# A transformer's pieces in another order, and self query and key transfers as four pieces

**Trace summary.** How to read it: one execution, slowest core, us unless ns; L and a number is a source line. 1 busy time by engine, 2 the same in 40 slices (tenths; PEclk the granted TensorE clock), 3 DMA queues, 4 the chain that set the end, 5 groups by cost and what they waited for, 6 DMA issues and landing times. The chain is left out here.

```text
span 3301.3 us, 56260 instructions
## 1 busy us (share of the span) xinstructions
PE 2748.2 (83%) x15450; PEld 1230.6 (37%) x15451; DVE 2116.1 (64%) x5279; ACT 1613.9 (49%) x2817; POOL 679.8 (21%) x861
## 2 busy tenths in 40 slices
PE   5457857789889898899889898899889898897688
PEld 3235522233333333333333333333333333333266
DVE  7882356676667676677667676676667676653245
ACT  3222203455555555555555555555555555564234
POOL 3442221212212121212122121212212121210000
PEclk8778957899999999999999999999999999999689
DMA  0003121212122212212122212212121212200000
GB/s 31 0 0 125 61 70 40 62 52 56 30 66 59 65 36 56 66 48 66 37 66 56 55 47 58 66 47 61 38 70 54 53 43 61 66 18 17 20 19 23
DMA packets 82598, 162.00 MB, mean 49 GB/s; under 512 B 28374, under 2 KB 69170, under 8 KB 76754
## 3 DMA queue, kind: packets, MB, share of 16 engines
q1 hardware_dynamic: 81298, 156.49, 17.1%
q0 software_dynamic: 1024, 2.10, 0.2%
HBM read 119.95 MB, written 36.25 MB: 47 GB/s over the span
## 5 line engine op out<-in xcount | busy, mean ns | idle before, releaser
L1198 ACT ACTIVATE tf_probs<-tf_s_ps 128x512 f32<-128x512 f32 x2016 | 1133.8, 597 | 912.9 <-PE tf_s_ps L1109 814.4
L1285 DVE TENSOR_REDUCE tf_neg_maxM<-tf_m_ps 128x1 f32<-128x512 f32 x1536 | 980.4, 678 | 264.1 <-PE tf_m_ps L1081 263.9
L1109 PE MATMUL tf_s_ps<-tf_q_hat,tf_k_hat 76*128 76x512 bf16 x1536 | 608.7, 400 | 122.0 <-DMA tf_q_hat<-tf_max_partsM 101.6
L1081 PE MATMUL tf_m_ps<-tf_k_hat,tf_q_hat 73*128 73x512 bf16 x1536 | 607.5, 404 | 58.2 <-DVE tf_neg_maxM L1285 30.2
L1293 DVE TENSOR_REDUCE tf_neg_maxC<-tf_m_ps 128x3 f32<-128x480 f32 (+2 forms) x552 | 317.4, 612 | 259.4 <-PE tf_m_ps L1092 259.3
L1135 PE MATMUL tf_o_ps<-tf_probs,tf_v_aug 128*9 128x512 f32 x3072 | 406.3, 601 | 0.0
L1081 PEld LDWEIGHTS tf_m_ps<-tf_k_hat,tf_q_hat 73*128 73x128 bf16 x1536 | 153.0, 100 | 571.9 <-DVE tf_neg_maxM L1285 398.3
L1092 PE MATMUL tf_m_ps<-tf_ck_hat,tf_cq_hat 73*128 73x160 bf16 x1536 | 205.6, 244 | 123.9 <-DMA tf_cq_hat<-tf_cq_rows 101.6
L1109 PEld LDWEIGHTS tf_s_ps<-tf_q_hat,tf_k_hat 76*128 76x128 bf16 x1536 | 154.0, 101 | 292.0 <-ACT tf_probs L1198 116.7
L1092 PEld LDWEIGHTS tf_m_ps<-tf_ck_hat,tf_cq_hat 73*128 73x128 bf16 x1536 | 119.2, 101 | 336.5 <-issue 164.5
L848 POOL TENSOR_TENSOR tf_roped<-tf_own,tf_partner 128x512 f32<-128x512 f32 (+1 forms) x96 | 104.2, 1085 | 528.5 <-DVE tf_partner L1268 528.5
(11 more groups left out here) (339 smaller groups left out, 3565.6 us busy)
## 6 DMA issues: line engine op xcount, KB each, us to landing
tf_q_hat<-tf_q_rows SPq DMA_DIRECT2D x24, 1152.0 KB
tf_k_hat<-tf_k_rows SPq DMA_DIRECT2D x72, 384.0 KB
tf_cq_hat<-tf_cq_rows SPq DMA_DIRECT2D x24, 1152.0 KB
tf_q_rows<-tf_parts_q SPq DMA_DIRECT2D x24, 384.0 KB, 2.6
tf_k_rows<-tf_parts_k SPq DMA_DIRECT2D x24, 384.0 KB, 2.6
tf_cq_rows<-tf_parts_cq SPq DMA_DIRECT2D x24, 384.0 KB, 2.5
tf_ck_hat<-tf_ck_rows SPq DMA_DIRECT2D x72, 120.0 KB
moe_w_in<-in_m_in_dram SPq DMA_DIRECT2D x8, 512.0 KB, 6.7
```

Of the source, the lines that this page charges most:

```text
L1081: mm(m_banks[st.bank_of("M", piece)][:, :], q_hat[b][0:ROWS_MAX, head, q * P:(q + 1) * P], k_hat[b][0:ROWS_MAX, head, :], start=True, stop ...
L1109: last = mm(out[:, :], k_hat[b][0:ROWS_ALL, head, kt * P:(kt + 1) * P], q_hat[b][0:ROWS_ALL, head, :], start=True, stop=True)
L1198: nc.scalar.activation(probs[c % PROBS][:, :], s_banks[st.bank_of("S", piece)][:, :], ACT.Exp)\
L1285: nc.vector.tensor_reduce(neg_max["M"][:, piece[2]:piece[2] + 1], m_banks[st.bank_of("M", piece)][:, :], AX.X, ALU.max, negate=True).then_ ...
```

**Starting point.**

| | us |
|---|---|
| median of 3 runs | 3305.27 (3303.38 to 3306.72) |
| the profiled execution's own time | 3303.06 |
| its span | 3301.3 |
| PE busy in the span | 2748.2 (83%) |
| DVE busy | 2116.1 (64%) |
| ACT busy | 1613.9 (49%) |
| POOL busy | 679.8 (21%) |

**Reference program.**

```python
# 6 layers, D = 128, 16 heads of 8, hidden 512
xn = _adaln(x, noise_emb, n1_w[i], n1_b[i])
q, k, v = jnp.split(xn @ qkv_w[i].T, 3, axis=-1)
q = _rope(q.reshape(B, L, H, HD)); k = _rope(k.reshape(B, L, H, HD)); v = v.reshape(B, L, H, HD)
x = x + _attn(q, k, v, src_mask).reshape(B, L, D) @ so_w[i].T          # self attention
xn = _adaln(x, noise_emb, n2_w[i], n2_b[i])
q = _rope((xn @ cq_w[i].T).reshape(B, L, H, HD))
k = _rope((context @ ck_w[i].T).reshape(B, LC, H, HD)); v = (context @ cv_w[i].T).reshape(B, LC, H, HD)
x = x + _attn(q, k, v, ctx_mask).reshape(B, L, D) @ co_w[i].T          # cross attention, 154 keys
xn = _adaln(x, noise_emb, n3_w[i], n3_b[i])
x = x + (gelu(xn @ f1_w[i].T + f1_b[i]) @ f2_w[i].T + f2_b[i])
```

**Change tried.** The slots of the plan are other ones, now given as lists, and the sending of a unit's self queries and keys, and the reading of them, are two pieces each instead of one. On SyncE the order stays: cross keys, cross queries, weights and the cross maxima's rows come before queries sent, keys sent, queries read, keys read, and the self maxima's rows after them; the weights of C now come ahead of the cross maxima's rows.

```diff
@@ -523,16 +523,36 @@
 
 
 
-MAX_SLOTS = ([c for c in range(15) for _ in range(2)] + [15, 15, 18, 19, 20, 21, 23, 25, 26]
-             + [c for c in range(28, 39) for _ in range(2)] + [39, 40, 41])
-CROSS_MAX_SLOTS = [16 + gr * 12 // 23 for gr in range(23)]
+MAX_SLOTS = [
+    0, 0, 1, 2, 2, 3, 3, 4, 4, 4, 6, 6, 8, 8, 8, 8, 9, 9, 9, 10, 10, 10, 11, 11, 12, 12, 14, 15, 15, 16,
+    16, 16, 19, 21, 24, 25, 26, 27, 28, 29, 29, 30, 31, 31, 31, 31, 32, 32, 33, 33, 33, 34, 34, 35, 35, 36,
+    36, 37, 37, 37, 39, 39, 41, 42]
+CROSS_MAX_SLOTS = [
+    16, 16, 17, 17, 17, 17, 17, 17, 18, 18, 18, 19, 20, 20, 21, 22, 23, 23, 23, 23, 24, 25, 26]
+B_SCORE_SLOTS = [
+    0, 1, 1, 1, 2, 2, 3, 4, 4, 4, 4, 4, 5, 6, 7, 8, 8, 8, 8, 9, 10, 10, 11, 11, 11, 11, 11, 11, 12, 12, 14,
+    14, 15, 15, 15, 16, 17, 18, 19, 19, 20, 21, 21, 22, 23, 23, 23, 23, 24, 24, 25, 26, 26, 27, 28, 28, 29,
+    29, 29, 30, 30, 31, 31, 32]
+D_SCORE_SLOTS = [
+    32, 33, 33, 34, 34, 35, 35, 36, 36, 37, 37, 38, 38, 38, 42, 43, 44, 45, 45, 46]
+B_PV_SLOTS = [
+    3, 5, 7, 10, 11, 13, 14, 17, 19, 20, 23, 25, 27, 30, 32, 33]
+B_COPY_SLOTS = [
+    9, 18, 26, 33]
+B_NORM_SLOTS = [
+    18, 23, 35, 37]
+D_PV_SLOTS = [
+    36, 38, 43, 46]
+D_NORM_SLOTS = [
+    42, 44, 46, 47]
 TIMES = {
-    "R": {"read": 39},
-    "C": {"attT": 0, "proj": 1, "ck": 2, "stats": 2, "ckr": 3, "apply": 4, "send_k": 4, "lnT": 5, "q": 7, "qr": 8,
-          "send_q": 8, "weights": 31, "maxT": 28, "cv": 18},
-    "E": {"attT": 9, "proj": 10, "stats": 11, "apply": 13, "lnT": 15, "bias": 16, "up0": 16, "up1": 16, "up2": 17,
-          "up3": 17, "down": 18, "weights": 22},
-    "A": {"weights": 0, "stats": 20, "apply": 22, "lnT": 24, "q": 25, "qr": 27, "k": 30, "kr": 32, "send": 36, "v": 47},
+    "R": {"read_q": 35, "read_k": 38},
+    "C": {"attT": 0, "proj": 1, "stats": 2, "ck": 3, "ckr": 4, "apply": 4, "lnT": 6, "q": 7, "qr": 7, "send_k": 10,
+          "cv": 13, "send_q": 17, "weights": 19, "maxT": 28},
+    "E": {"attT": 8, "proj": 10, "stats": 11, "apply": 11, "bias": 13, "lnT": 14, "up0": 16, "up1": 16, "up2": 17,
+          "up3": 17, "down": 18, "weights": 19},
+    "A": {"weights": 1, "stats": 19, "apply": 24, "lnT": 25, "q": 26, "qr": 28, "k": 29, "kr": 31, "send_q": 33,
+          "send_k": 34, "v": 46},
     "M": {"maxT": 43},
 }
 
@@ -542,19 +562,18 @@
     plan = [[] for _ in range(49)]
     put = lambda slot, *piece: plan[slot].append(piece)
     for c in range(B_CHUNKS):
-        put(c // 2, "B", "scores", c)
+        put(B_SCORE_SLOTS[c], "B", "scores", c)
+    for c in range(D_CHUNKS):
+        put(D_SCORE_SLOTS[c], "D", "scores", c)
+    for n in range(16):
+        put(B_PV_SLOTS[n], "B", "pv", n)
+        if n % 4 == 3:
+            put(B_COPY_SLOTS[n // 4], "B", "copy", n // 4)
+            put(B_NORM_SLOTS[n // 4], "B", "norm", n // 4)
     for g in range(HG):
-        for n, slot in enumerate((0, 0, 1, 1, 2)):
-            put(33 + 3 * g + slot, "D", "scores", 5 * g + n)
-    for n in range(16):
-        put(2 * n + 3, "B", "pv", n)
-        if n % 4 == 3:
-            put(2 * n + 4, "B", "copy", n // 4)
-            put(2 * n + 5, "B", "norm", n // 4)
-    for g in range(HG):
-        put(37 + 3 * g, "D", "pv", g)
-        put(37 + 3 * g, "D", "copy", g)
-        put(min(39 + 3 * g, 48), "D", "norm", g)
+        put(D_PV_SLOTS[g], "D", "pv", g)
+        put(D_PV_SLOTS[g], "D", "copy", g)
+        put(D_NORM_SLOTS[g], "D", "norm", g)
     for f in range(64):
         put(MAX_SLOTS[f], "M", "max", f)
     for gr in range(len(CROSS_MAX) - 1):
@@ -920,21 +939,28 @@
                              mask.rearrange("(o a) t -> o a t", o=1).broadcast_to([1, HEADS, w]))\
                     .then_inc(rows_loaded[n], 16)
 
-            def send_self(st, piece):
-                u = st.unit("A")
-                send("q", q_d, u)
-                send("k", k_d, u)
-
-            def read(st, piece):
-                u, b = st.unit("R"), st.batch("R")
+            def send_self_q(st, piece):
+                send("q", q_d, st.unit("A"))
+
+            def send_self_k(st, piece):
+                send("k", k_d, st.unit("A"))
+
+            def rows_free(st):
                 if st.l is None and st.s0 < 0:
                     sp.wait_ge(rows_set, len(ROWS_FIRST) + (0 if st.s0 == -2 else len(ROWS_LATER)))
                     sp.wait_ge(setup_done, CONSTANTS)
 
                 if st.has("B"):
                     hold(s_ready, st.at("S", ("B", "scores", B_CHUNKS - 1))[0] + 1)
-                load_q("q", q_hat[b % 2], q_d, u)
-                load_k("k", k_hat[b % 2], k_d, mask_d[b:b + 1, :], u)
+
+            def read_q(st, piece):
+                rows_free(st)
+                load_q("q", q_hat[st.batch("R") % 2], q_d, st.unit("R"))
+
+            def read_k(st, piece):
+                b = st.batch("R")
+                rows_free(st)
+                load_k("k", k_hat[b % 2], k_d, mask_d[b:b + 1, :], st.unit("R"))
 
             def cross_k(st, piece):
                 u, b = st.unit("C"), st.batch("C")
@@ -964,7 +990,8 @@
             sp.dma_start(f2_b[:, :], ins["f2_b"][0].broadcast_to([P, D])).then_inc(w_e_loaded, 16)
             loop_steps(sp, run_plan({
                 ("A", "weights"): weights, ("C", "weights"): weights, ("E", "weights"): weights,
-                ("A", "send"): send_self, ("R", "read"): read, ("C", "send_k"): cross_k, ("C", "send_q"): cross_q,
+                ("A", "send_q"): send_self_q, ("A", "send_k"): send_self_k, ("R", "read_q"): read_q,
+                ("R", "read_k"): read_k, ("C", "send_k"): cross_k, ("C", "send_q"): cross_q,
                 ("M", "maxT"): max_rows, ("C", "maxT"): max_rows}))
 
         @block.tensor
```

**Estimate beforehand.** TensorE was taken to bound the transformer; 5 to 6 us a step from the cross wait, some from the self wait, less 2 us of short waits, made net about 5 us in some 24 steps, 120 us: 3180 us, range 3085 to 3300.

**After the run.** New time over old: 0.9405, so faster.

| | before | after |
|---|---|---|
| median, us | 3305.99 | 3106.93 |
| ratio to before | 1 | 0.9405 (95% interval 0.9383 to 0.9427) |
| the profiled execution's own time, us | 3303.06 | 3117.48 |
| its span, us | 3301.3 | 3115.7 |

The kernel is 199 us faster, 6%. The forecast was 3180 us, with a range from 3085 to 3300. The profiled execution of the kernel after was the longest of its four, so the traces show 186 us of the 199.

What follows compares the result with a forecast made beforehand.

Steps and rivals of the forecast that it cites:

- The bound, and the clock behind each stall: Transformer step: TensorE busy about 95 of 105.5 us, idle mostly in two waits; a clock of 0.95 loses about 5 us.
- The cross query rows: Before the first cross maximum: 4 us more work against a 3.28 us stall; wait nearly vanishes, saving 5 to 6 us a step.
- The self maxima's rows: Before the first self score: about 1.2 us more work behind transposed self maxima against a 3.24 us stall; wait shrinks, stays.
- The new short waits: On TensorE: six scores or six cross maxima crowd one slot, paced by ScalarE or VectorE; 2 us of new short waits.
- The transfer queue: On the transfer queue nothing moves: the four pieces stand in the two's order, with no other piece between.

**Why the prediction was right in direction and too small in size.**

**The main cause** is that TensorE's two long waits in each step of the transformer went away, with the slow clock behind them. Before, a step of 106 us lost 4.0 us waiting for the cross query rows and 3.6 for the rows of the self maxima. With only these two mended in the old table, by starting the cross maxima one slot later and making the self keys up to two slots earlier and the rotated half of the self queries one, the kernel took 3103.6 us, 0.9404 of the kernel before; the full change took 3106.9, 0.9405. Taken together, the other new slots neither gave nor cost anything that could be measured.

**The bound, and the clock behind each stall: right in kind, the clock's price somewhat too high.** The prediction put the idle time in two DMA waits and added about 5 us a step for a slow clock. After the change the mean granted clock is 0.99, from 0.95. Over whole steps, a step lost 5.2 us of idle time and 3.2 us of busy time, so over a third of the gain was work that ran faster. The two levels show in matmuls of one shape: behind a stall in the kernel before, at a granted clock of 0.50 (1.2 GHz, from 1363.50 to 1365.70 us), they took 0.63 us, and at 1.00 (2.4 GHz, from 1367.05 to 1369.10 us) 0.38; 0.38 is also the median in a step without a stall after the change. The Trainium skill, "TensorE: Matmul & The Clock Gate", section "HAM oscillation — how this bites in real kernels", tells of a loop in which a wait for DMA in every turn makes every next turn start at the half clock, so that the price is paid each time. The trace agrees: of 0.95 and 0.99, the lower mean belongs to the kernel that stalls twice in every step.

**The cross query rows: right, and nearly of the right size.** The prediction counted 4 us of work newly put between the rotated cross queries and the first cross maximum, against a stall of 3.28, and expected 5 to 6 us a step, short waits elsewhere not yet taken off. Moving only the cross maxima by one slot gave 113 us, 4.7 us in each of 24 steps with the short waits that came of it, and cut that wait from 75.6 us in 19 steps to 2.6.

**The self maxima's rows: the step that failed.** The prediction said that behind the transposed self maxima come 1.2 us more work against a stall of 3.24, so that the wait would shrink but stay. It took the start of the wait to be the matmul that transposes the maxima. The runs show that it starts earlier, at the self keys: GpSimd cuts them into parts, they are sent, 2.3 MB of query and key rows are read back, and the maxima's rows land behind these. In the kernel before, the transfer queue itself waits for the last part of the keys before it can send them and issue the reads (700 to 2600 us):

```profile
SPq L64 <- POOL tf_parts_k L858: 131.4, 18, 7.8
```

Four more scores put behind the transposed maxima brought 0.22%: the score still started 19.8 us after the read of the query rows was issued, against 19.5 before (medians over 19 steps), and the idle time went to waits for ScalarE, and once to a wait with no cause in the profile, instead. Making the keys earlier, with nothing changed behind the maxima, brought 89 us, 3.7 us a step. The change does the same: by its lists, TensorE does five more self maxima, two more self scores, one more product and one more normalisation than before between the rotated keys and the first score. The wait fell from 3.6 us a step to 0.5, and the score starts a median 19.9 us after the read's issue.

The median time from the issue of the maxima's rows to their landing shows the queue at work. They are the same 16 KB each, first in the kernel before, then with four more scores behind the transposed maxima, then with the keys made earlier (issues in all, KB each, median us to landing):

```profile
tf_q_hat<-tf_max_partsM SPq DMA_DIRECT2D x72, 16.0 KB, 4.9
```

```profile
tf_q_hat<-tf_max_partsM SPq DMA_DIRECT2D x72, 16.0 KB, 6.1
```

```profile
tf_q_hat<-tf_max_partsM SPq DMA_DIRECT2D x72, 16.0 KB, 2.9
```

Issued sooner behind the big reads they take longer, issued later they take less; in the kernel after it is 3.2. In one step of the kernel before, the query read was issued at 1661.25 us, the maxima's rows at 1673.90, and the score started at 1680.30. What the DMA engines moved in between stands in the last column, in GB/s; ahead of it are the engines' busy times, the granted clock and the DMA share:

```profile
1661.25:1673.90 12.65, 12.17 (x89) 3.70 (x89) 7.01 (x18) 8.10 (x15) 0.00 (x0) 1.00 0.68 176
1673.90:1678.20 4.30, 3.33 (x28) 1.48 (x20) 0.79 (x3) 1.19 (x2) 0.00 (x0) 1.00 0.48 136
1678.20:1680.30 2.10, 0.00 (x0) 0.01 (x1) 0.00 (x0) 0.00 (x0) 0.00 (x0) 1.00 0.05 14
```

In the 4.3 us behind the rows' issue 0.58 MB moved, twelve times the 48 KB of the three transfers of rows, so the big reads were still under way. In one step each of this kernel, of the one with four more scores behind the maxima and of the one with the keys earlier, the traffic fell below 100 GB/s for good at the same point, 16 us after the query read's issue. The Trainium skill, "DMA: Bandwidth & Descriptors", section "Queues, rings and completion order", says that on each DMA engine the descriptors are consumed in the order of the ring. The trace agrees: the small transfers land when the traffic of the reads ends, a median 6.1 to 2.9 us after their own issue. No run took the reads away.

**The new short waits: of the right size, but not from crowded slots.** The prediction took off 2 us a step for crowded slots. The two long waits gave up 7.1 us a step (4.0 and 3.6, of which 0.5 is left), and TensorE's idle time fell by 5.2, so about 1.9 came back as shorter waits and gaps. The three largest short waits of the kernel before, from 700 to 2700 us:

```profile
PE tf_m_ps L1081 <- DVE tf_neg_maxM L1285: 23.0, 69, 0.5
PE tf_m_ps L1092 <- DVE tf_neg_maxC L1293: 17.4, 56, 0.4
PE tf_s_ps L1109 <- ACT tf_probs L1198: 9.0, 19, 0.5
```

After the change the scores wait 35.4 us for ScalarE, 1.4 us a step more, a projection waits 9.9 us for it that did not before, and 13.5 us come in waits with no cause in the profile. Against that, the cross maxima no longer wait for VectorE, and the self maxima wait 14.4 us. But the kernel with the two moves alone, in which no slot is newly crowded, has the same 5.8 us of idle time a step. So the term came out near its size by luck: crowded slots are not needed for it. Where only the keys were made earlier, the score's waits of 0.8 to 1.9 us for its rows were followed by a granted clock of 1.00, so they cost no more than their own length.

**The transfer queue: right.** The prediction said that the four pieces stand in the order that the two had. With the pieces alone, the kernel took 3304.88 us, a ratio of 1.0 (0.9989 to 1.0011). In the trace after the change too, no other transfer stands between the sent keys, the two reads and the maxima's rows of a step.

In sum, about 5 us a step, 120 us, were forecast and 199 us measured. The term that was mis-sized is that of the self maxima's rows: put at about 1 us a step, it was worth 3.7 when the keys alone were moved. With the 4.7 us of the cross maxima's move that makes 8.4, and a step of the kernel after is 8.5 us shorter.

**What to carry to other kernels.**

A wait that names a small transfer may belong to the large ones ahead of it in the queue: compare the time from the issue of each to the end of the wait over a few steps, and the one that keeps constant is where the chain starts. Then put work between that start and the waiting matmul, not behind a later link. In an interleaved plan look for the few long waits that come back in every step before redoing the table, and count for each the clock that TensorE loses behind it.

**What the runs showed of the hardware that was not expected.**

Once the score no longer waited for its rows, another wait came to light at the same place, once in four steps, as often as the loop over layers turns (its body holds four steps). The timeline of TensorE after the change:

```profile
1504.04 0.60 PE L1079 MATMUL tf_l_ps<-main_ident,tf_o_sb 128*128 128x128 f32 x4
1507.87 0.39 PE L1136 MATMUL tf_s_ps<-tf_q_hat,tf_k_hat 76*128 76x512 bf16 x1 [3.23 <-issue]
...
1509.37 0.63 PE L1136 MATMUL tf_s_ps<-tf_q_hat,tf_k_hat 76*128 76x512 bf16 x1
```

TensorE sat 3.23 us with nothing in the profile to wait for, and the matmul behind it took 0.63 us. Four such waits make 13.5 us from 700 to 2600 us, 12.8 in the old table with only the keys made earlier and 12.4 with the cross maxima later as well, and none of them shows before, when the wait for rows lay over it. Four more scores behind the transposed maxima let one of 3.3 us show. In the 4 us ahead of each of the four scores after the change, the instruction queue q14 moved two or three packets; ahead of the other 16 first scores from 700 to 2600 us it moved none, but for one packet ahead of one. The traces of the two other kernels with such waits show the same. That points to instructions that are fetched when the loop turns. Whether the turn of the loop is the cause was not tried.
